# Node scores through DRAM instead of through TensorE in a three-layer graph-attention kernel

**Profile.** The page is one execution under the profiler, slowest core; times in us unless marked ns, Lnnn a source line. Parts: engine busy times, 40 slices in busy tenths (PEclk is TensorE's granted clock), DMA queues, the critical chain, the costliest instruction groups (busy, mean ns, idle before and its releaser), DMA issues.

```text
span 1213.2 us, 25136 instructions
## 1 busy us (share of the span) xinstructions
PE 1176.3 (97%) x8353; PEld 830.9 (68%) x8353; DVE 1012.9 (83%) x3326; ACT 1018.6 (84%) x1846; POOL 858.4 (71%) x882
## 2 busy tenths in 40 slices
PE   5999999999999999999999999999999999999994
PEld 4776666667767676777777767777676777677663
DVE  7799998998977888788878878887888888887755
ACT  4799987788888888888888888888999999999663
POOL 1646585887676666657666766676788989987876
PEclk9799999999999999999999999999999999999998
DMA  8976354244322223233222223323343444444421
GB/s 252 235 184 157 75 130 114 62 113 88 60 62 55 54 62 54 53 54 62 54 52 54 62 59 52 60 59 65 76 97 88 105 105 96 88 108 100 108 60 63
DMA packets 248749, 107.16 MB, mean 88 GB/s; under 512 B 204936, under 2 KB 240812, under 8 KB 248620
## 3 DMA queue, kind: packets, MB, share of 16 engines
q1 hardware_dynamic: 248620, 105.57, 39.4%
HBM read 42.62 MB, written 12.58 MB: 45 GB/s over the span
## 4 chain that ended last, share of the span: by engine, by line
PE 88%; DVE 5%; issue 2%; ACT 2%; POOL 2%; DMA 1%; SPq 0%; ACTq 0%; DVEq 0%; POOLq 0%
PE f_bank L490 38%; PE f_bank L502 37%; PE xb L477 10%; PE s_bank L463 2%; DVE junk L1079 1%; POOL x_store L1574 1%; PE xb L517 1%; DVE x_store L1192 1%; DVE mask L1090 1%; DVE g_lo L1181 1%; DMA stage<-in_adj 1%; DVE bs L1160 0%; ACT e L751 0%; ACT g_hi L793 0%; DMA pt_lo<-p_lo 0%
## 5 line engine op out<-in xcount | busy, mean ns | idle before, releaser
L502 PE MATMUL f_bank<-w_hi,g_hi 128*128 128x256 bf16 x1532 | 417.6, 273 | 0.5
L502 PE MATMUL f_bank<-w_hi,g_lo 128*128 128x256 bf16 x1532 | 417.6, 273 | 0.0
L502 PE MATMUL f_bank<-w_lo,g_hi 128*128 128x256 bf16 x1532 | 417.6, 273 | 0.0
L1181 DVE TENSOR_TENSOR g_lo<-f_bank,g_hi 128x512 bf16<-128x512 f32 x384 | 261.3, 681 | 86.6 <-ACT g_hi L793 86.0
L785 ACT ACTIVATE f_bank<-f_bank,cols 128x512 f32<-128x512 f32 x384 | 252.5, 657 | 95.2 <-PE f_bank L490 94.4
L490 PE MATMUL f_bank<-nt_hi,w_hi 128*128 128x512 f16 x768 | 291.8, 380 | 5.8 <-DVE g_lo L1181 4.1
L490 PE MATMUL f_bank<-nt_lo,w_hi 128*128 128x512 f16 x768 | 291.6, 380 | 0.0
L490 PE MATMUL f_bank<-nt_hi,w_lo 128*128 128x512 f16 x768 | 291.6, 380 | 0.0
L793 ACT ACTIVATE g_hi<-f_bank 128x512 bf16<-128x512 f32 x384 | 226.7, 593 | 55.0 <-PE f_bank L502 52.3
L1574 POOL TENSOR_TENSOR x_store<-x_store,g_row 128x512 f32<-128x512 f32 x94 | 155.1, 1671 | 124.7 <-DVE x_store L1192 124.7
L502 PEld LDWEIGHTS f_bank<-w_hi,g_hi 128*128 128x128 bf16 x1532 | 149.8, 98 | 55.5 <-issue 2.7
(11 more groups left out here) (85 smaller groups left out, 2032.3 us busy)
## 6 DMA issues: line engine op xcount, KB each, us to landing
x_store<-in_x SPq DMA_DIRECT2D x16, 512.0 KB, 4.6
stage<-in_adj SPq DMA_DIRECT2D x16, 512.0 KB, 5.0
mask<-mask_store SPq DMA_DIRECT2D x32, 256.0 KB, 2.9
stage<-in_x SPq DMA_DIRECT2D x16, 512.0 KB, 3.9
out<-stage SPq DMA_DIRECT2D x15, 512.0 KB, 3.2
x_store<-in_L_gnn_W SPq DMA_DIRECT2D x6, 1024.0 KB, 7.2
mask_store<-mask SPq DMA_DIRECT2D x16, 256.0 KB, 2.9
pt_hi<-p_hi SPq DMA_TRANSPOSE x48, 3.0
```

What stands on the lines that cost most here:

```text
L502: mm = pe.matmul(f2_bank[:, t, :], a[q % 3][:, t * P:(t + 1) * P], b[:, l, c, :], start=(c == 0 and i == 0 and t % 2 == 0), stop=(c == FC ...
L1181: dve.tensor_tensor(g_lo[q % 3][:], f1_bank[q % NB1][:], g_hi[q % 3][:], ALU.subtract)\
```

**Timings so far.**

- median of 3 runs: 1213.88 us (1213.3 to 1214.42)
- profiled execution: 1215.14 us, span 1213.2 us
- TensorE busy: 1176.3 us (97%)
- VectorE, ScalarE busy: 1012.9 us (83%), 1018.6 us (84%)
- GpSimd busy: 858.4 us (71%)
- chain that ended last: PE 88%, DVE 5%, issue 2%, ACT 2%, POOL 2%, DMA 1%
- `s_bank` transposes in that chain: 2%
- DMA queue, share of 16 engines: 39.4%
- mask load, 256 KB, issue to landing: 2.9 us (median of 32)
- 16-bit transposes by DMA, issue to landing: 3.0 to 3.1 us

**Task.**

```python
for l in range(3):
    si = x @ attn_w[l, :d]
    sj = x @ attn_w[l, d:]
    scores = si[:, :, None] + sj[:, None, :] + attn_b[l]
    scores = jnp.where(scores >= 0, scores, 0.2 * scores)
    scores = jnp.where(mask, scores, -jnp.inf)
    attn = jax.nn.softmax(scores, axis=-1)
    agg = jnp.einsum('bij,bjd->bid', attn, x)
    h = layernorm(x + agg, g1[l], beta1[l])
    ff = jax.nn.gelu(h @ W1[l] + b1[l], approximate=False) @ W2[l] + b2[l]
    x = layernorm(h + ff, g2[l], beta2[l])
```

**Change tried.** From unit 13 on SyncE stores the 512 values `sj` of a unit to DRAM and loads them back into all 128 partitions, as the SBUF tile `score_row`. The four transposes of these 35 units are gone, and `row_max` reads `score_row` in their place. The DRAM buffer has two slots. Besides, GpSimd waits for `row_bias` of unit `w + 2` ahead of `x_low(w)` for units 6 to 10 too.

```diff
@@ -50,6 +50,8 @@
     adj_d = adj.rearrange("(u g) (r q) j -> u q g r j", g=G, q=P)
     MASK_BYTES = P * T * N * 2
 
+    FIRST_BY_DMA = 13
+    score_store = nc.dram_tensor("score_store", [2, G * N], F32, kind="Internal").ap()
     mask_store = nc.dram_tensor("mask_store", [PL * MASK_BYTES], U8, kind="Internal").ap()
 
     with ExitStack() as ctx:
@@ -112,6 +114,7 @@
         b2_row = nrm[2][:, 0:L, :]
 
         dots = sb("dots", [P, 2, T], F32)
+        score_row = sb("score_row", [P, G, N], F32)
         smax = sb("smax", [P, T], F32)
         cb = [sb(f"cb{i}", [P, T], F32) for i in range(2)]
         nzm = sb("nzm", [P, T], F32)
@@ -161,6 +164,8 @@
         s_conv1 = sem("s_conv1")
         s_conv = sem("s_conv")
         s_sj = sem("s_sj")
+        s_dots_out = sem("s_dots_out")
+        s_score_in = sem("s_score_in")
         s_smax = sem("s_smax")
         s_cb = sem("s_cb")
         s_nz = sem("s_nz")
@@ -291,6 +296,22 @@
                     sp.wait_ge(s_agg, G * w)
                 sp.wait_ge(s_plo, w + 1)
                 sp.dma_start(pt_lo[:].rearrange("p t c n -> p (t c) n"), p_lo[:], transpose=True).then_inc(s_ptlo, 16)
+
+            def store_dots(w):
+                k = w - FIRST_BY_DMA
+                if k >= 2:
+                    sp.wait_ge(s_score_in, 16 * (k - 1))
+                sp.wait_ge(s_dots, 2 * T * w + T)
+                sp.dma_start(score_store[w % 2].rearrange("(t q) -> q t", q=P), dots[:, 1, :],
+                             allow_slow_non_contiguous=True).then_inc(s_dots_out, 16)
+
+            def load_scores(w):
+                k = w - FIRST_BY_DMA
+                sp.wait_ge(s_dots_out, 16 * (k + 1))
+                if k > 0:
+                    sp.wait_ge(s_smax, w)
+                sp.dma_start(score_row[:].rearrange("q g n -> q (g n)"), score_store[w % 2].partition_broadcast(P))\
+                  .then_inc(s_score_in, 16)
 
             def load_x0(v):
                 if v - LAST0 >= 2:
@@ -431,6 +452,8 @@
                 if u + 1 < U:
                     transpose_n_high(u + 1)
                     transpose_n_low(u + 1)
+                if FIRST_BY_DMA <= u + 5 < U:
+                    store_dots(u + 5)
                 if layer(u + 6) == 0:
                     load_x(u + 6)
                     load_adj(u + 6)
@@ -439,6 +462,8 @@
                 if u + 3 < U:
                     transpose_p_high(u + 3)
                     transpose_p_low(u + 3)
+                if FIRST_BY_DMA <= u + 5 < U:
+                    load_scores(u + 5)
                 if layer(u - 2) == L - 1:
                     store_out(u - 2)
 
@@ -719,7 +744,7 @@
                     pe.wait_ge(s_w1lo, KD * L)
                     pe.wait_ge(s_w2lo, L)
                     pe.wait_ge(s_whi, 2 * L)
-                iteration(u, u + 2 < U, u + 4 < U)
+                iteration(u, u + 2 < U, u + 4 < FIRST_BY_DMA)
             project(U - 1, 5)
             project(U - 1, 6)
             q = FC * (U - 1) + FC - 1
@@ -1068,7 +1093,9 @@
                         dve.wait_ge(s_x[w % XS], 16 * (w // XS + 1))
                     else:
                         dve.wait_ge(s_xa, w - PL + 1)
-                    if w > 0:
+                    if w > FIRST_BY_DMA:
+                        dve.wait_ge(s_dots_out, 16 * (w - FIRST_BY_DMA))
+                    elif w > 0:
                         dve.wait_ge(s_sj, w)
                 elif w > 0:
                     dve.wait_ge(s_cb, w)
@@ -1097,7 +1124,11 @@
 
             def row_max(w):
                 l = layer(w)
-                dve.wait_ge(s_sj, w + 1)
+                if w < FIRST_BY_DMA:
+                    dve.wait_ge(s_sj, w + 1)
+                else:
+                    dve.wait_ge(s_score_in, 16 * (w - FIRST_BY_DMA + 1))
+                of_node = s_bank if w < FIRST_BY_DMA else score_row
                 if l == 0:
                     dve.wait_ge(s_conv, w + 1)
                 else:
@@ -1106,7 +1137,7 @@
                     dve.wait_ge(s_exp, T * w)
                     dve.wait_ge(s_bias, w)
                 for t in range(T):
-                    v = dve.tensor_tensor_reduce(ty[:, t, :], s_bank[:, t // R, :], mask[w % 2][:, t, :], 1.0,
+                    v = dve.tensor_tensor_reduce(ty[:, t, :], of_node[:, t // R, :], mask[w % 2][:, t, :], 1.0,
                                                  LEAST, ALU.add, ALU.max, smax[:, t:t + 1])
                 v.then_inc(s_smax, 1)
 
...
             rstd(1, 2)
+            pool.wait_ge(s_cb, 9)
             x_low(6)
...
             rstd(1, 3)
+            pool.wait_ge(s_cb, 10)
             x_low(7)
...
             rstd(0, 7)
+            pool.wait_ge(s_cb, 11)
             x_low(8)
...
             split_w2_low(2)
+            pool.wait_ge(s_cb, 12)
             x_low(9)
...
             rstd(0, 9)
+            pool.wait_ge(s_cb, 13)
             x_low(10)

```

**Effect.** Run time went up by 2.8%.

The changed kernel takes 1247.72 us against 1213.66 us before (medians of 4 runs each): a ratio of 1.028 (95% interval 1.026 to 1.030), 34 us slower.

The account below looks back on a forecast made before the run. The prediction took TensorE alone to set the pace where the change acts. Saving 35 x 0.44 = 15.4 us, with the new waits counted as zero to 1 us of gain, it forecast 1198.5 us, range 1196 to 1203.5 us.

Parts of the forecast that it names:

- The step that failed: Row maxima of the 35 units without transposes: reading SBUF instead of PSUM was to cost about the same.
- The saving, 15.4 us: TensorE's chain between two blocks of matmuls: removing four transposes was to save 0.44 us per unit, 35 x 0.44 = 15.4 us.
- TensorE is busy all the time: Both stretches where the change acts: TensorE alone sets the pace, so whatever leaves its stream should leave the end time.
- The few us that ScalarE was to give back in the last layer: Last layer: the shorter period of 23.4 us raises ScalarE to 95%, and its fixed order may give back a few us.
- The new waits in the first units: GpSimd's x_low of unit 7 goes behind the row bias ending at 175.3 us; counted as zero to 1 us gain.
- The step that `x_low` would still be in time for its aggregation: Unit 7: x_low, 2.3 us long, was to end near 177.7 us, just ahead of the aggregation at 178.5 us.
- The rival it named: Single-float stores clog the queue; row maxima wait about 1 us per unit, 35 us, ending near 1234 us; chance of slower 0.04.
- That the scores would be there in time: The 256 KB score load per unit was to land about 7 us before the row maxima that read it.

**Why the prediction was wrong.**

**The main cause.** The changed kernel is 34 us slower because the row maxima, with both inputs in SBUF, take turns with GpSimd's elementwise work on SBUF: 1443 ns each instead of 416 ns. Moving that operand from PSUM to SBUF in the kernel before, with the transposes kept and no DMA added, took 1251.1 us against 1214.5 us. Making GpSimd wait until the row maxima are done brought them back to 418 ns with the same operands. The Trainium skill, page "SBUF — State Buffer", sections "Who interferes with whom" and "Summary: rules for kernel authors", states this as a rule: a VectorE instruction with two SBUF inputs contends with a GpSimd instruction that reads SBUF, and the one that comes second is blocked until the first is done. The traces agree, with 1443 ns beside GpSimd, 418 ns with GpSimd held back, and 416 ns with one input in PSUM.

**The step that failed.** The prediction said that the row maxima would read SBUF instead of PSUM "with about the same cost". It gave no row for this and left out what else was running, although it had itself noted a short VectorE operation that took 1.22 us beside GpSimd's work (the row bias of unit 9). The trace of before had both halves of the answer. The node dots, VectorE operations with both inputs in SBUF (`junk<-x_store,attn_row`, 128x256), took 0.42 us each; two that ran beside GpSimd's `x_low` took 1.38 and 1.36 us. `n_lo`, an operation of VectorE with two inputs in SBUF, stretched the GpSimd work that began beside it: 3.42 us for its two halves, where the next two, on the same tile and of the same size, took 2.49 us. The row maxima reading PSUM ran beside both at 0.42 us. In the timeline of before (start us, us, engine, line, operation):

```profile
140.28 0.42 DVE L1079 SCALAR_TENSOR_TENSOR junk<-x_store,attn_row 128x256 f32<-128x256 f32 x1
...
142.03 2.72 POOL L1574 TENSOR_TENSOR x_lo<-x_store,x_hi 128x512 bf16<-128x512 f32 x2
142.36 1.38 DVE L1079 SCALAR_TENSOR_TENSOR junk<-x_store,attn_row 128x256 f32<-128x256 f32 x1
...
712.58 1.22 DVE L1175 TENSOR_TENSOR n_lo<-nrm,n_hi 128x1024 f16<-128x1024 f32 x1
712.74 3.42 POOL L1574 TENSOR_TENSOR x_store<-x_store,g_row 128x512 f32<-128x512 f32 x2 [2.59 <-DVE x_store L1192]
...
715.44 0.42 DVE L1109 CUSTOM_DVE_ANT_0 ty<-s_bank,mask 128x256 f32<-128x256 f32 x1
...
716.13 0.42 DVE L1109 CUSTOM_DVE_ANT_0 ty<-s_bank,mask 128x256 f32<-128x256 f32 x1
716.24 2.49 POOL L1574 TENSOR_TENSOR x_store<-x_store,beta_row 128x512 f32<-128x512 f32 x2
...
718.68 2.50 POOL L1574 TENSOR_TENSOR nrm<-nrm,shift_row 128x512 f32<-128x512 f32 x2
```

So the row maxima stood in the longest stretch of a unit in which GpSimd works without a break, 712.74 to 721.18 us, and the price could have been estimated from rows: four times one half of GpSimd's work, about 4 x 1.25 us for a unit in place of 4 x 0.35 us. In the changed kernel they start 1.40 us apart.

**How 144 us of VectorE became some 41 us.** With the transposes away and the DMAs in place, the kernel took 1206.5 us when the row maxima read PSUM and 1247.7 us when they read SBUF. In the middle of the run VectorE had room (82% busy before), and a unit took 24.27 us instead of 23.73 us. Over the last 12 units, where both VectorE and GpSimd have more to do, a unit took 25.79 us instead of 23.73 us, so some 25 of the 41 us arose there; VectorE was 98% busy from 850 to 1050 us. TensorE waited for VectorE's `g_lo` behind the row maxima: 34.8 us in all against 4.1 us before.

**The saving, 15.4 us, was a mis-sized term.** It counted the whole 0.44 us that the four transposes fill in TensorE's chain, for 35 units. But taking them out, with the DMAs added and the operand in PSUM, gave 5.6 us (1212.1 to 1206.5 us), and a unit in the middle took 23.73 us instead of 23.90 us. The transposes stood between the last `project` block of a unit and the first of the next, with one `hidden` block of 1.29 us. That next `project` may write its PSUM bank only when `add_ff` on VectorE has read it, 1.23 us that start after the last `project`. Before, `add_ff` ended 0.30 us ahead of the `project` that needs it, and 0.15 us seem to be the least, so about 0.15 of the 0.44 us were there to save; the rest returned as a wait of TensorE at that place. Even without the collision the time would have lain above the range of 1196 to 1203.5 us. "TensorE is busy all the time" says that nothing waits as things stand; it doesn't say how soon the next wait would begin. The few us that ScalarE was to give back in the last layer did not show: in that kernel a unit took 23.73 us there too, with ScalarE 93% busy.

**The new waits in the first units were sized too small.** They were given 0 to 1 us. In the changed kernel the row bias of unit 13 runs at 267.46 us instead of 273.63 us. The prediction looked at the row bias of unit 9 alone, which takes 0.23 us instead of 1.22 us. More was gained just ahead of it, by the four normalisations of `x_store` on VectorE: with `x_low` of unit 7 held back they take 1.38 us, where they took 4.88 us beside GpSimd's work (first the kernel before, then the changed one):

```profile
169.31 4.88 DVE L1192 TENSOR_SCALAR x_store<-x_store,mv,rs 128x256 f32<-128x256 f32 x4
...
168.30 1.38 DVE L1223 TENSOR_SCALAR x_store<-x_store,mv,rs 128x256 f32<-128x256 f32 x4 [0.30 <-POOL rs L1594]
```

The wait of TensorE for `g_lo` that followed, 2.4 us, is gone. The step that `x_low` would still be in time for its aggregation held: it ends at 173.16 us, the aggregation starts at 173.38 us, and TensorE is busy throughout from 120 to 240 us. The store and the load then took part of it back: in the kernel with the store and the load that keeps all transposes and reads PSUM, a lead of 5.7 us at that row bias had shrunk to 1.2 us at the transpose of nt_hi of unit 11 (304.00 against 305.24 us), where the first stores meet the last loads of the inputs.

**The rival it named was right in direction and wrong in mechanism.** It had the row maxima wait for scores from a clogged queue, for about 1234 us. They never waited for the load (idle time 0.0 us ahead of them), and the kernel with all transposes, the store, the load and PSUM operands took 1212.1 us. The stores do hold up the queue, as the last section shows, but the row maxima did not pay for it. That the scores would be there in time was right: the load landed in 3.6 us.

**What to carry to other kernels.**

Before you move an operand of VectorE from PSUM to SBUF, count its inputs in SBUF and look in the timeline at what GpSimd does in that stretch; if two inputs lie in SBUF and GpSimd reads SBUF too, price each of the operations at one GpSimd instruction (here 1.40 us a row maximum, where GpSimd's halves took 1.37 us). One input in SBUF was no safeguard here either: the four normalisations, with one tensor and two scalars per partition as inputs, took 1.22 us each beside GpSimd. A wait that keeps GpSimd away heals the operation, but it is only free where GpSimd has slack, and here in the last layer it had not. Work taken from a full engine is worth no more than the slack of the next wait behind it (here 0.15 us of 0.44 us): look in the timeline at when that wait's releaser ends before you count the whole of it.

**What the runs showed of the hardware that was not expected.**

A store of 512 single floats, 2 KB in all, held up the queue far more than its size tells. In the kernel with the transposes kept and the DMAs added, the transpose of `p_hi`, which is issued after the store, took 9.1 us to land (median) where it took 3.0 us before, and that of `nt_hi`, issued ahead of the store, stayed at 3.1 us.

```profile
pt_hi<-p_hi SPq DMA_TRANSPOSE x48, 9.1
...
nt_hi<-n_hi SPq DMA_TRANSPOSE x48, 3.1
```

The store and the mask load both stand between the two, and the mask load stood there before as well. In the unit looked at, the load of the scores landed before the next store was issued (708.0 against 713.95 us), so the store is what is new there; no run has the store alone. In the middle of the run this cost nothing: the period of a unit was 23.90 us with and without it.
